# VectorE's order inside the feed-forward items, chosen by layer

**Trace summary.** One profiled execution on the slowest core, in us unless ns is written; L12 is line 12 of the kernel. 1 busy time (PEld: TensorE's weight loads), 2 busy tenths in 40 slices (PEclk: granted clock), 3 DMA queues, 4 the chain that ended last, 5 costly groups with the idle time before them and its releaser, 6 DMA issues. The chain is left out here.

```text
span 2462.9 us, 56322 instructions
## 1 busy us (share of the span) xinstructions
PE 2116.9 (86%) x23398; PEld 1565.7 (64%) x23398; DVE 1809.3 (73%) x2815; ACT 1462.6 (59%) x2389; POOL 1058.3 (43%) x800
## 2 busy tenths in 40 slices
PE   2799999998989868999868999999989997597968
PEld 1566666666666645555536667676666664495758
DVE  3688888888888646777727888888888884563556
ACT  0477776766666515666546776766666674363635
POOL 4665555545555210000035565655555450550245
PEclk8799999999999968999979999999999998698979
DMA  7000000079999995000000000000000003121122
GB/s 151 1 2 1 2 2 2 1 78 105 111 137 129 126 127 51 2 2 2 2 1 1 2 2 2 2 2 2 2 2 2 1 2 76 54 66 37 35 75 80
DMA packets 211376, 90.91 MB, mean 37 GB/s; under 512 B 79700, under 2 KB 206721, under 8 KB 210996
## 3 DMA queue, kind: packets, MB, share of 16 engines
q1 hardware_dynamic: 202596, 72.27, 24.5%
q0 software_dynamic: 6080, 11.76, 1.5%
q10 hardware_dynamic: 2448, 3.28, 0.6%
HBM read 24.31 MB, written 63.41 MB: 36 GB/s over the span
## 5 line engine op out<-in xcount | busy, mean ns | idle before, releaser
L490 POOL TENSOR_TENSOR work<-work,rot_tables 128x512 f32<-128x512 f32 x256 | 382.6, 1515 | 317.3 <-ACT work L594 317.3
L498 POOL TENSOR_TENSOR work<-work 128x1024 f32<-128x1024 f32 x128 | 304.8, 2381 | 283.6 <-DVE work L924 278.4
L941 DVE TENSOR_TENSOR work<-work,small 128x1024 f32<-128x1024 f32 x128 | 234.4, 1833 | 56.6 <-ACT small L608 50.1
L924 DVE TENSOR_TENSOR work<-work,rot_tables 128x1024 f32<-128x1024 f32 x128 | 219.3, 1713 | 11.6 <-ACT work L594 11.6
L1081 DVE TENSOR_REDUCE small<-psum 128x4 f32<-128x1024 f32 x128 | 156.6, 1223 | 90.3 <-PE psum L1582 88.5
L1482 PE MATMUL psum<-centered,ffn_w 128*128 128x256 f32 x768 | 191.2, 401 | 3.0 <-DVE centered L985 2.9
L705 ACT ACTIVATE work<-psum 128x1024 f32<-128x1024 f32 x128 | 131.0, 1024 | 88.7 <-PE psum L1582 88.4
L1323 PE MATMUL psum<-qkv_w_hi,h_hi 128*128 128x512 f32 x384 | 180.0, 469 | 2.2 <-ACT work L594 2.2
L1420 PE MATMUL psum<-work 64*128 64x128 f32 (+1 forms) x2048 | 178.9, 304 | 0.0
L1482 PEld LDWEIGHTS psum<-centered,ffn_w 128*128 128x128 f32 x768 | 146.0, 197 | 31.2 <-DVE centered L985 4.4
L1453 PE MATMUL psum<-work,v 128*32 128x192 f32 (+1 forms) x4096 | 164.8, 302 | 0.0
(11 more groups left out here) (279 smaller groups left out, 5266.1 us busy)
## 6 DMA issues: line engine op xcount, KB each, us to landing
h_area<-mean_weights SPq DMA_DIRECT2D x24, 2048.0 KB
tile_x<-h_area SPq DMA_DIRECT2D x39, 128.5 KB, 2.1
stage<-in_consts ACTq DMA_DIRECT2D x1, 2817.0 KB, 12.0
tile_x<-h_area SPq DMA_DIRECT2D x39, 64.5 KB, 1.8
work<-in_x SPq DMA_DIRECT2D x4, 512.0 KB, 27.2
expert_w<-in_ew SPq DMA_DIRECT2D x1, 2048.0 KB, 8.4
expert_w<-in_ew SPq DMA_DIRECT2D x8, 256.0 KB, 6.6
work<-y_tokens SPq DMA_DIRECT2D x4, 512.0 KB, 6.1
```

What stands on the lines that cost most here:

```text
L490: last = pool.tensor_tensor(b[:, :, :, o_], a[:, :, :, i_], tab[:, l, 1, t, :, o_].unsqueeze(2).to_broadcast([P, 2, HEADS, 32]), ALU.mult)
L498: pool.tensor_tensor(rC[:, t, :], rC[:, t, :], rB[:, t, :], ALU.add).then_inc(f_sum, 1)
L924: dve.tensor_tensor(g(rC[:, t, :]), g(rA[:, t, :]), tab[:, l, 0, t, :, :].unsqueeze(2).to_broadcast([P, 2, HEADS, DH]), ALU.mult)\
L941: dve.tensor_tensor(c_, c_, sm[0][:, 96 + 16 * t:112 + 16 * t].unsqueeze(2).to_broadcast([P, 16, DH]), ALU.mult).then_inc(f_nrm, 1)
```

**Old kernel.**

| | before |
|---|---|
| median of three executions | 2474.99 us (2468.91 to 2475.39) |
| the profiled execution: its time, its span | 2465.03 us, 2462.9 us |
| PE busy | 2116.9 us (86%) |
| DVE busy | 1809.3 us (73%) |
| ACT busy | 1462.6 us (59%) |
| POOL busy | 1058.3 us (43%) |
| 120 to 513 us, mostly first-layer items: PE, DVE busy of 393 us | 370.90, 331.06 us |
| 1560 to 1940 us, the same of the second call, of 380 us | 349.62, 332.19 us |

**Computes.**

```python
def _layer(x, wqkv, qs, ksc, wo, lg, lb, w1, b1, w2, b2):
    h = shift_token(x)
    q, k, v = split(h @ wqkv)              # 8 heads of 64
    q = l2norm(q) * qs
    k = l2norm(k) * ksc
    q, k = rotary_xpos(q, k)               # q * cos * scale + rotate_half(q) * sin * scale
    o = local_attention(q, k, v)           # window of 64 and the one before it, softmax
    x = x + o @ wo
    h = layernorm(shift_token(x)) * lg + lb
    a, g = split(h @ w1 + b1)
    x = x + (a * gelu(g)) @ w2 + b2
    return x
for l in range(DEPTH):                     # DEPTH = 2
    x = _layer(x, ...)
```

```python
x = x + 0.5 * _L0_ffn_ref(_layernorm(x, axis=-1), ...)
```

**Change tried.** In steps with k < 16 (`early`; the new item is one of the first layer) DVE does its instructions in another order. The first cosine pass follows the residual of the old item, ahead of the middle item's score maxima; the first sum of squares comes ahead of `m_out`; `gated` comes behind the second sum of squares and `clip`. In all other steps the order is the one of before. No instruction is added or taken away, and no other engine's order is touched.

```diff
                 for k in range(-2, ITEMS + 2):
...
+                    early = k < SEQS
...
                     if old:
                         resid(i - 2)
+                    if new and early:
+                        cosines(i, 0)
                     if mid:
                         s_max(i - 1, 0)
...
                     if old:
                         y_normed(i - 2)
-                    if new:
+                    if new and not early:
                         cosines(i, 0)
+                    if new and early:
+                        sums(i, 0)
                     if mid:
                         m_out(i - 1)
                     if new:
-                        sums(i, 0)
+                        if not early:
+                            sums(i, 0)
                         cosines(i, 1)
-                    if old:
+                    if old and not early:
                         gated(i - 2)
                     if new:
                         sums(i, 1)
                         clip(i)
+                    if old and early:
+                        gated(i - 2)
                     if pre:
                         x_center(n)
```

**Outcome.** The edit hardly moved the run time (-0.37%).

| | before | after |
|---|---|---|
| median of 20 executions | 2468.03 us | 2458.72 us |
| ratio to before, 95% interval | | 0.9963 (0.9951 to 0.9976) |
| profiled execution, span | 2462.9 us | 2454.3 us |
| DVE busy | 1809.3 us | 1784.2 us |
| usual first-layer step | 24.24 us | 23.80 us |

The step lengths are the distances from one `k_out` copy (L910) to the next. The same work takes DVE 25 us less, which is waiting inside its instructions. The page of the kernel after has these groups (behind the bar: busy us in all, mean ns of one, idle time before them); the kernel before had 304.8 (2381 ns), 234.4 (1833) and 219.3 (1713) in the same three.

What follows compares the result with a forecast made beforehand. TensorE and DVE were taken to bound the 24.2 us first-layer step in turn, with only waits changing. An average of +0.5 us a step over 32 steps gave +15 us: 2490 us, range 2457 to 2525.

Steps and rivals of the forecast that it cites:

- good case: First-layer step: with `clip` and the centring earlier, the exponentials come about 0.35 us earlier, for -0.35 us a step.
- strongest way to the other side: DVE wins both places against POOL, every step gains 0.35 us, and the time is 2464 us; chance of faster 0.35.
- The mechanism of the turns: DVE and POOL passes over SBUF don't run side by side; a cosine pass took 2.20 us, held by POOL's sum.
- The cost of the early cosines: At the score maxima: 1.1 us later if DVE gets between POOL's two sine passes, 2.3 us if it waits for both.
- What is given back: At the exponentials: about 0.35 us earlier, since the later GELU and its table load hold ScalarE.
- I estimate +0.5 us a step on average: Mean change of a first-layer step, over 32 steps +15 us; chances: faster 0.35, within 0.3% 0.2, slower 0.45.
- first race: First cosine pass, near 309.9, against POOL's two sine passes (308.78 to 311.28): maxima 1.1 or 2.3 us later.
- bad case: The first cosine pass has to wait for both of POOL's sine passes: about +0.95 us a step.
- second race: `clip` against POOL's sum of 2.36 us: if the sum gets in first, `gated`, centring and exponentials come about 1.7 us late.

**Why the kernel became faster, and where the prediction failed.**

The prediction was 2490 us, slower, from +0.5 us a first-layer step on average. The measured change is -9.3 us, from 2468.03 to 2458.72 us, a ratio of 0.9963, and the usual first-layer step is 0.44 us shorter. The good case that the prediction described, and gave as the strongest way to the other side, is what happened. (A step runs from one `k_out`, DVE's copy of the keys out of PSUM, to the next. `clip` is a small DVE instruction of 32 columns that bounds the sums of squares ahead of the norms; `gated` is DVE's product with the output of GELU, and frees two PSUM banks.)

**The cause.** The change takes two waits of TensorE out of a first-layer step (0.91 us for the exponentials, 0.45 us for the centred x) and puts one of 0.88 us in, for the score maxima that the early cosine pass delays. It does so only as a pair of moves. With the early cosines the second cosine pass no longer waits for GpSimd's sum (1.51 us in place of 2.20 us), and with `gated` behind it `clip` doesn't wait for GELU: it starts 13.98 us after the step's `k_out` in place of 15.98 us, and the centring of x behind it comes early enough to end a wait of 1.47 us of ScalarE ahead of the exponentials. GELU, which ScalarE does before them, comes 1.01 us later, so the exponentials start 0.45 us earlier. Made alone, the cosine move left `clip` at 16.56 us, the exponentials 1.03 us later than with both moves, and the kernel took 2491.73 us against 2474.62 us of the one before (ratio 1.0076); made alone, the `gated` move let TensorE wait 2.35 us for the banks and the kernel took 2539.1 us (ratio 1.0264). Neither half is worth anything without the other.

**The mechanism of the turns: right for the passes that it named.** The prediction held that a DVE pass and a GpSimd pass over SBUF exclude each other, and named two places where this change meets that: the first cosine pass between two sine passes, and `clip` ahead of the sum. Both are there. It doesn't hold for every DVE pass: the sums of squares took 1.21 us beside a running sine pass too. The Trainium skill, in SBUF — State Buffer, under Terms, calls the shared port pair "exclusive, held for the full instruction"; the traces agree, with 2.35 us for a `clip` of 32 columns that takes 0.16 to 0.18 us when it is first.

**The cost of the early cosines: right.** It was put at 1.1 us later maxima if DVE gets in between the two sine passes. The maxima now start 5.70 us after `k_out` in place of 4.55 us (305.42 - 299.72 and 310.08 - 305.53), 1.15 us later, and TensorE lost 0.88 us on them.

**What is given back: right, a little low.** It was put at 0.35 us a step net, with GELU and its table load as what holds ScalarE; it is 0.44 us, by that chain. The step that fills the pipeline gave 3 us in each call, which wasn't foreseen: 3.9 us of waiting for exponentials had been followed there by 5 us at 1.2 GHz. That the good case's 2464 us, 11 us below the time before, lies near the measured -9.3 us is in part luck: the first-layer stretches gave 16 us, and 7.5 us of it were lost elsewhere.

**The step that failed: "I estimate +0.5 us a step on average".** The step gained 0.44 us instead. The sum of the prediction is a mean over the outcomes of two races, and the loss of the second, of `clip` against the sum, was called likely. In the changed kernel both races are run with the same distances in nearly every step, and both are won: in thirteen first-layer steps in a row (109 to 418 us), and in thirteen of the second call, the first cosine pass takes 1.22 or 1.23 us, the second 1.50 or 1.51 us and `clip` 0.18 us. Only the last such step of each call loses the first race (2.32 us; the step is 0.62 us longer than before, where the prediction's bad case had about +0.95 us), and only the step that fills the pipeline has a slow `clip` (1.36 us).

That the margins are as thin as the prediction said was shown by moving them: with one small extra instruction ahead of the early cosine pass, which starts 0.21 us later by it, the pass takes 2.19 us, a step in which nothing else goes wrong 24.96 us in place of 23.80 us, and the ratio to the kernel before is 1.0281 in place of 0.9963. With the same instruction ahead of `clip`, which starts 0.09 us later by it, `clip` comes behind the sum in 24 of 28 steps, such a step takes about 25.67 us or more (the prediction had put the delay at 1.7 us; it is 1.87 us), and the ratio is 1.0141. At that margin the outcomes do mix; at the margin of the change itself they don't.

Which side of such an edge the kernel falls on could be estimated from the rows: the residual ends at 309.93 us and POOL's first sine pass, half of 2.50 us from 308.78, at 310.03 us. That gave the first race to DVE by 0.1 us. The second race is closer, since both engines go on from the end of the second cosine pass: DVE's sum of squares and POOL's second sine pass are both listed to 313.67 us, and `clip` starts at 313.70 us, the sum at 313.75 us. With such races the likeliest case should be forecast, with the other as its range, and not a mean that lies near neither.

**What stays open.** The first-layer stretches give 16.1 us in the profiles, and 7.5 us of it are missing at the end of the span. One part can be seen, not explained: the stretch from the first attention's last score maximum to the next `k_out` takes 63.7 us in place of 56.5 us, with TensorE's granted clock at 0.59 (1220 to 1282.6 us) in place of 0.77 (1230 to 1285.6 us), while the attention ahead of it takes about 4 us less. The same stretch took 61.1 to 63.8 us in the four other kernels, so the kernel before may be the odd one; no run here separates it.

**What to carry to other kernels.**

Where two engines take turns on a port, read the order of arrival at each meeting, not the mean of its outcomes: the loop of this kernel repeated one outcome in 26 of 28 steps, and 0.09 us decided between 0.18 and 2.35 us. And look for what holds the next engine once the first wait is gone: 2.00 us of earlier `clip` were worth 0.45 us. Moves of one engine's order should be tried in pairs when the first opens a gap that only the second can use. A gain that hangs on a margin of 0.05 us should be noted as such, since any small later edit ahead of it can lose more than the whole gain.

**What the runs showed of the hardware.**

- In the changed kernel DVE got a turn between two GpSimd passes that stand back to back, where it came before the first had ended: the cosine pass stands at 304.16 us, half of the sine pair's usual 2.50 us from 302.97 us would end at 304.22 us, and the pair grew to 3.54 us while the cosine pass took 1.23 us. Where it came at the end of the first (422.07 us, the half of the pair at 422.06 us), it waited for both and took 2.32 us.
- The tie is decided within hundredths of a microsecond: in the kernel with the extra instruction ahead of `clip`, with `clip` listed 0.04 us behind the sum's start in both cases, it took 0.16 us in one step and 2.35 us in another.
- It is not only large passes that are held. A `clip` of 32 columns waited for a sum of 1024 columns; the reductions of squares (L930), of 1.21 us and one SBUF input, took 1.20 to 1.22 us whether or not a sine pass ran beside them.
- Waits of 1.73 to 3.87 us of TensorE in this loop were at times followed by a stretch at the lower clock (0.50, or 1.2 GHz, from 104 to 109 us in the kernel before). It cost about 1.5 us a step: in steps that lost `clip`'s turn 25.67 us became 27.17 us. Steps with the same wait of 1.73 us also went without it.
